# Four input transfers, the high products of two tiles first, and new orders with 60 idle products, in a fused two-layer attention and expert kernel

### Which function is being tuned?

```python
x = x + L0(_gn(x))                    # window attention on group-normed x (8x8 windows, shifted by 4)
t = _to_tokens(x)
t = t + _L1_attn_ref(_ln_t(t), w_qkv, w_out)          # causal attention, 16 heads of 16
t = t + _L1_ffn_ref(_ln_t(t), gate_w, gate_b, expert_w, expert_b)   # top 2 of 8 experts

def _gn(v, G=32, eps=1e-05):
    g = v.reshape(B_, H_, W_, G, C_ // G)
    m = jnp.mean(g, axis=(1, 2, 4), keepdims=True)
    s = jnp.var(g, axis=(1, 2, 4), keepdims=True)
    return ((g - m) / jnp.sqrt(s + eps)).reshape(v.shape)

# in L0, on the windows xw of the normed input:
q = (xw @ Wq.T).reshape(-1, N, HEADS, d).transpose(0, 2, 1, 3)
k = (xw @ Wk.T).reshape(-1, N, HEADS, d).transpose(0, 2, 1, 3)
v = (xw @ Wv.T + bv).reshape(-1, N, HEADS, d).transpose(0, 2, 1, 3)
qn = q / jnp.maximum(jnp.linalg.norm(q, axis=-1, keepdims=True), 1e-12)
kn = k / jnp.maximum(jnp.linalg.norm(k, axis=-1, keepdims=True), 1e-12)
```

### What does the change do?

- The first pair's input comes in four transfers (by half of the channels and by image) instead of two, and VectorE takes its statistics in the order image 0, image 1.
- ScalarE's group norm of the high parts is cut in two phases, image 0 (G2b) and image 1 (G2c); between them for pair 0 it copies the v weights' high parts (P2).
- Pair 0's tiles G3a and G3b first run all their high x high products; a new phase G3e then adds the products with low parts to both, and both are complete only there. Before, G3a alone put its high product first and finished before G3b.
- All three lists of orders are new, and the idle products stand ahead of other phases: 60 instead of 70. Two lie ahead of pair 1's first group mean and six ahead of tile G3c of pair 0, where there were none before.

The diff, with each list of orders cut to its first lines:

```diff
@@ -71,32 +71,32 @@
 ORDER = {engine: [(name, int(pair)) for name, pair in (item.split(".") for item in order.split())] for engine, order in {
     "tensor": """
-        G2a.0 G2b.0 G3a.0 G3b.0 G2a.1 G2b.1 T1.0 G3c.0 G3d.0 T2.0 G3a.1 G3b.1 G3c.1 G3d.1 T3.0 G4k.0 T6.0 G4q.0 M0.0 M1.0 Mr0.0
-        G4q.1 Ws1.0 M2.0 G4k.1 M0.1 M3.0 M1.1 Ws0.0 Mr0.1 Wv1.0 Mr1.0 M2.1 Wv0.0 Ws2.0 Ws3.0 B.0 M3.1 Ws0.1 Mr1.1 Wv2.0 Wv3.0 Ws3.1
-        Wt0.0 Wt1.0 Wt2.0 Wt3.0 Ws2.1 WOt0.0 Ws1.1 WOt1.0 WOp0.0 WOp1.0 Wv3.1 Wv2.1 Wv1.1 Wv0.1 Wt3.1 Wt2.1 Wt1.1 Wt0.1 L1t0.0
...
+        G2a.0 G2b.0 G3a.0 G3b.0 G3e.0 G2a.1 T1.0 G2b.1 T2.0 G3c.0 G3d.0 G3a.1 G3b.1 G3c.1 T3.0 G3d.1 G4q.0 T6.0 G4k.0 M0.0 M1.0
+        Mr0.0 G4q.1 Ws1.0 M2.0 G4k.1 Ws0.0 M0.1 M3.0 M1.1 Wv0.0 Mr1.0 M2.1 Ws2.0 Mr0.1 B.0 Wv1.0 Ws3.0 Ws0.1 M3.1 Wv3.0 Wt0.0 Mr1.1
+        Wt1.0 Ws3.1 Wv2.0 WOt0.0 Ws2.1 Wt3.0 Wt2.0 WOp0.0 WOt1.0 Ws1.1 Wv3.1 WOp1.0 Wv0.1 Wv1.1 Wv2.1 Wt1.1 Wt0.1 Wt3.1 Wt2.1 WOt0.1
...
     """,
     "scalar": """
-        G2b.0 P2.0 G3a.0 G3b.0 G2b.1 G3c.0 G3d.0 T2.0 G3a.1 G3n.0 G3b.1 T2x.0 G3c.1 G3d.1 G4k.0 G4q.0 G3n.1 G4o.0 Mr0.0 P4.0 G4q.1
-        Ws1.0 G4k.1 P3.0 Ws0.0 Wv1.0 Mr1.0 Mr0.1 Wv0.0 Ws2.0 Ws3.0 P6.0 G4o.1 Ws0.1 Mr1.1 Wv2.0 Wv3.0 Ws3.1 Ws2.1 WOt0.0 WOt1.0
-        Ws1.1 Wv3.1 Wv2.1 Wv1.1 L1n.0 Wv0.1 L1y.0 WOt1.1 L1t1.0 WOt0.1 L1t0.0 L1n.1 L2q.0 L1y.1 L1t0.1 L1t1.1 L2k.0 L2q.1 L2k.1
...
+        G2b.0 P2.0 G2c.0 G3a.0 G3b.0 T2.0 G2b.1 G2c.1 G3c.0 G3d.0 G3a.1 G3n.0 T2x.0 G3b.1 G3c.1 G3d.1 G4q.0 G4k.0 G3n.1 Mr0.0 P3.0
+        G4o.0 G4q.1 Ws1.0 G4k.1 Ws0.0 P4.0 G4o.1 Wv0.0 Mr1.0 Ws2.0 Mr0.1 P6.0 Wv1.0 Ws3.0 Ws0.1 Wv3.0 Mr1.1 Ws3.1 Wv2.0 WOt0.0 Ws2.1
+        WOt1.0 Ws1.1 Wv3.1 Wv0.1 Wv1.1 L1n.0 Wv2.1 L1y.0 WOt0.1 L1t0.0 WOt1.1 L1t1.0 L1n.1 L2q.0 L1y.1 L1t0.1 L1t1.1 L2k.0 L2q.1
...
     """,
     "vector": """
-        G1.0 G2a.0 G2b.0 P1h.0 P1.0 G3x0.0 P2.0 G1.1 G2a.1 G3x1.0 G2b.1 G3a.0 T1.0 G3x0.1 G3x1.1 G3b.0 G3c.0 G3d.0 G3n.0 T2.0 G3m.0
-        G3a.1 T3.0 G3b.1 G3c.1 G3d.1 T5.0 G4b.0 G3n.1 M0.0 M1.0 G3m.1 G4b.1 M2.0 Ws1.0 M0.1 M3.0 M1.1 Ws0.0 M2.1 Ws2.0 Ws3.0 B.0
-        M3.1 R.0 R.1 Ws0.1 Wt0.0 Wt2.0 Wt3.0 Wt1.0 Ws3.1 WOt0.0 Ws2.1 WOt1.0 Ws1.1 WOp0.0 WOp1.0 L1n.0 Wt3.1 Wt2.1 Wt0.1 Wt1.1
...
+        G1.0 G2a.0 G2b.0 P1h.0 P1.0 G3x0.0 P2.0 G1.1 G2a.1 T1.0 G3x1.0 G3a.0 G2b.1 G3b.0 G3x0.1 G3x1.1 T2.0 G3c.0 G3d.0 G3n.0 G3a.1
+        G3m.0 G3b.1 T3.0 G3c.1 G3d.1 G3n.1 G4b.0 T5.0 M0.0 M1.0 G3m.1 M2.0 G4b.1 Ws1.0 Ws0.0 M0.1 M3.0 M1.1 M2.1 Ws2.0 B.0 R.0 R.1
+        Ws3.0 M3.1 Wt0.0 Ws0.1 Wt1.0 Ws3.1 WOt0.0 Wt3.0 Wt2.0 Ws2.1 WOp0.0 WOt1.0 Ws1.1 WOp1.0 L1n.0 Wt0.1 Wt1.1 Wt3.1 Wt2.1 WOt0.1
...
     """,
     "gpsimd": """
@@ -108,7 +108,7 @@
-FILL = {("M0", 0): 7, ("M1", 0): 2, ("Mr0", 0): 7, ("G4q", 1): 5, ("Ws1", 0): 2, ("M0", 1): 5, ("M1", 1): 2, ("Ws1", 1): 1, ("Wt2", 1): 3, ("Wt1", 1): 1, ("WOt0", 1): 1, ("L2q", 0): 1, ("L2k", 0): 1, ("LM1a", 0): 6, ("LM2a", 0): 2, ("LM2a", 1): 5, ("LM1r", 0): 5, ("LM1b", 1): 6, ("S12", 0): 1, ("LT2", 0): 2, ("LT1", 1): 1, ("S23", 1): 2, ("LT2", 1): 2}
+FILL = {("G2a", 1): 2, ("G3c", 0): 6, ("G3b", 1): 1, ("T6", 0): 2, ("M0", 0): 4, ("Mr0", 0): 9, ("Ws1", 0): 2, ("M0", 1): 4, ("M3", 0): 3, ("Wv0", 0): 2, ("Mr1", 0): 2, ("Ws0", 1): 3, ("Wt2", 1): 1, ("L1t1", 0): 1, ("L2q", 0): 2, ("L1t0", 1): 3, ("LM1a", 0): 4, ("LM2c", 0): 1, ("S12", 0): 1, ("LM1b", 1): 2, ("V10", 0): 2, ("LM2r", 0): 2, ("LOt2", 1): 1}
 SPOT = {}
@@ -132,7 +132,7 @@
          "E2t": (1,), "E2s": (2,), "X0": (2,), "X1": (2,), "X2": (2,), "X3": (2,), "X4": (2,), "X5": (2,), "X6": (2,), "X7": (2,)}
 SIZES["B"] = (1,)
-FILLED_BY = {"V10": "V11", "V12": "V13", "V20": "V21", "V22": "V23"}
+FILLED_BY = {(f"V{blk}{m}", p): f"V{blk}{m + 1}" for blk in (1, 2) for m in (0, 2) for p in range(PAIRS)} | {("G3a", 0): "G3e", ("G3b", 0): "G3e"}
 BANKS = 8
@@ -153,7 +153,7 @@
             given[phase, p, k] = (b, begun[b], before)
             begun[b] += 1
             for m in range(b, b + size):
-                holder[m], until[m] = (phase, p, k), place[FILLED_BY.get(phase, phase), p]
+                holder[m], until[m] = (phase, p, k), place[FILLED_BY.get((phase, p), phase), p]
     return given
@@ -173,7 +173,7 @@
 PER = {
     "gn_mean": dict(G1=4), "gn_dev": dict(G2a=1), "gn_seed": dict(G2b=1), "gn_scale": dict(G2b=1),
-    "gn_norm": dict(G2b=4), "gn_y": dict(G3x0=2, G3x1=2), "xparts": dict(G3x0=1, G3x1=1),
+    "gn_norm": dict(G2b=2, G2c=2), "gn_y": dict(G3x0=2, G3x1=2), "xparts": dict(G3x0=1, G3x1=1),
     "qk_red": dict(G3a=1, G3b=1, G3c=1, G3d=1), "qk_ss": dict(G3n=1),
@@ -330,7 +330,7 @@
         S = {name: sem(name) for name in PER}
         identb_loaded, ident_loaded, avg_loaded, cpb_loaded, consts_loaded, later_loaded = (
             sem("identb_loaded"), sem("ident_loaded"), sem("avg_loaded"), sem("cpb_loaded"), sem("consts_loaded"), sem("later_loaded"))
-        x_first = [sem(f"x_first_{k}") for k in range(CT)]
+        x_first = [sem(f"x_first_{n}") for n in range(4)]
         x_second = sem("x_second")
         avg_made = sem("avg_made")
         xnat_loaded, res_ready, y_stored = ([sem(f"{name}_{p}") for p in range(PAIRS)] for name in ("xnat_loaded", "res_ready", "y_stored"))
@@ -369,7 +369,8 @@
         @block.sync
         def _(sp):
-            sp.dma_start(gn_c[0][:, 1], x_chan[0, 1]).then_inc(x_first[1], 16)
+            for img in range(2):
+                sp.dma_start(gn_c[0][:, 1, 256 * img:256 * img + 256], x_chan[0, 1, :, 256 * img:256 * img + 256]).then_inc(x_first[2 + img], 16)
             for n, (k, (a, b)) in enumerate(W_CHUNKS):
                 if n == 4:
                     sp.dma_start(gn_c[1][:], x_chan[1].rearrange("c p t -> p c t")).then_inc(x_second, 16)
@@ -442,7 +443,8 @@
         @block.scalar
         def _(act):
-            act.dma_start(gn_c[0][:, 0], x_chan[0, 0]).then_inc(x_first[0], 16)
+            for img in range(2):
+                act.dma_start(gn_c[0][:, 0, 256 * img:256 * img + 256], x_chan[0, 0, :, 256 * img:256 * img + 256]).then_inc(x_first[img], 16)
             act.preload_act_table_set("natural_log_exp_and_others")
             def rsqrt_seed(phase, i, val, mid, dst, seed, bias=None):
@@ -490,8 +492,11 @@
                     sm = sn["G1", i]
                     filled(act, "G2b", i)
                     rsqrt_seed("G2b", i, bank("G2b", i)[:, 0:NT], sm[:, 3], sm[:, 4], "gn_seed", eps[:])
+                if phase in ("G2b", "G2c"):
+                    sm = sn["G1", i]
                     wait(act, S["gn_scale"], at("gn_scale", "G2b", i, 1))
-                    for n in (0, 2, 1, 3):
+                    for n in (0, 2) if phase == "G2b" else (1, 3):
                         own = slice(256 * (n % 2), 256 * (n % 2) + 256)
                         act.activation(s_h[i][:, n // 2, own], gn_c[i][:, n // 2, own], ACT.Identity, bias=sm[:, 7, n:n + 1],
                                        scale=sm[:, 6, n:n + 1]).then_inc(S["gn_norm"], 1)
@@ -725,13 +730,13 @@
                 if phase == "G1":
                     own, st = mv["G1", i], st6[i]
-                    for k, n in enumerate(range(4)):
+                    for k, n in enumerate((0, 2, 1, 3)):
                         if i == 0:
-                            v.wait_ge(x_first[n // 2], 16)
+                            v.wait_ge(x_first[n], 16)
                         elif k == 0:
                             v.wait_ge(x_second, 16)
                         v.bn_stats(st[:, n, :], gn_c[i][:, n // 2, 256 * (n % 2):256 * (n % 2) + 256]).then_inc(v_step, 1)
-                    for k, n in enumerate(range(4)):
+                    for k, n in enumerate((0, 2, 1, 3)):
                         wait(v, v_step, at("v_step", "G1", i, k + 1))
                         v.bn_aggr(own[:, n, :], st[:, n, :]).then_inc(S["gn_mean"], 1)
                 if phase == "G2a":
@@ -761,7 +766,7 @@
                         v.tensor_scalar(gn_y[i][:, ct, own], gn_c[i][:, ct, own], sm[:, 6, n:n + 1], sm[:, 7, n:n + 1],
                                         ALU.mult, ALU.add).then_inc(S["gn_y"], 1)
                     wait(v, S["gn_y"], at("gn_y", phase, i, 2))
-                    wait(v, S["gn_norm"], at("gn_norm", "G2b", i, 2 * img + 2))
+                    wait(v, S["gn_norm"], at("gn_norm", ("G2b", "G2c")[img], i, 2))
                     v.tensor_tensor(s_l[i][:, :, own], gn_y[i][:, :, own], s_h[i][:, :, own].bitcast(F32),
                                     ALU.subtract).then_inc(S["xparts"], 1)
                 if phase in ("G3a", "G3b", "G3c", "G3d"):
@@ -954,31 +959,41 @@
                 for _ in range(FILL.get((phase, i), 0)):
                     pe.matmul(b[:, 0:512], identb[:], identb[:].unsqueeze(1).to_broadcast([P, 4, P]), start=True, stop=True)
-            def first_projection(phase, i):
-                qk, v = bank(phase, i)[:, 0:512], bank(phase, i)[:, 512:768]
-                (x_high, x_low), (qk_high, qk_low), (v_high, v_low) = tokens(i, 0, P), weights(W_CQK, W_CV), weights(W_CV, W_CO)
+            def first_high(phase, i):
```

(66 more changed lines are left out.)

6 lines of the change are left out of this document (4 added, 2 removed).

### What did one profiled run look like?

The page is one execution under the profiler, slowest core; times in us unless marked ns, Lnnn a source line. Parts: engine busy times, 40 slices in busy tenths (PEclk is TensorE's granted clock), DMA queues, the critical chain, the costliest instruction groups (busy, mean ns, idle before and its releaser), DMA issues. The chain is left out here.

```text
span 255.0 us, 8442 instructions; the slowest of 8 cores (248.9 to 255.0 us)
## 1 busy us (share of the span) xinstructions
PE 219.8 (86%) x3664; PEld 165.7 (65%) x3664; DVE 158.3 (62%) x340; ACT 114.1 (45%) x202; POOL 22.2 (9%) x32
## 2 busy tenths in 40 slices
...
DMA packets 6467, 9.04 MB, mean 35 GB/s; under 512 B 1508, under 2 KB 4896, under 8 KB 6176
## 3 DMA queue, kind: packets, MB, share of 16 engines
...
q0 software_dynamic: 160, 0.02, 0.5%
q10 hardware_dynamic: 144, 0.26, 0.3%
...
## 5 line engine op out<-in xcount | busy, mean ns | idle before, releaser
L932 PE MATMUL ps<-w_h,s_h 128*128 128x512 f32 (+1 forms) x140 | 50.0, 357 | 1.4 <-issue 0.5
L932 PE MATMUL ps<-w_h,s_l 128*128 128x512 f32 (+1 forms) x140 | 48.5, 346 | 0.0
L932 PE MATMUL ps<-w_l,s_h 128*128 128x512 f32 (+1 forms) x140 | 48.5, 346 | 0.0
L673 DVE SCALAR_TENSOR_TENSOR res<-ps,gates,res 128x256 f32<-128x256 f32 x64 | 30.6, 483 | 5.2 <-PE ps L932 1.7
L856 DVE TENSOR_REDUCE lm<-ps 128x4 bf16<-128x1024 f32 (+1 forms) x24 | 27.7, 1215 | 8.2 <-PE ps L1197 8.1
L932 PEld LDWEIGHTS ps<-w_h,s_h 128*128 128x128 f32 x140 | 26.7, 191 | 6.6 <-issue 1.9
L932 PEld LDWEIGHTS ps<-w_h,s_l 128*128 128x128 f32 x140 | 26.9, 192 | 3.4
L932 PEld LDWEIGHTS ps<-w_l,s_h 128*128 128x128 f32 x140 | 26.9, 192 | 3.1
L589 ACT ACTIVATE probs<-ps 128x768 f32<-128x768 f32 x32 | 23.8, 812 | 10.0 <-PE ps L1232 10.0
L432 POOL TENSOR_TENSOR w_l<-w_raw,w_h 128x512 fp32r<-128x512 f32 (+1 forms) x14 | 16.3, 1189 | 121.0 <-ACT w_h L470 105.1
L955 PE MATMUL ps<-identb 128*128 128x512 bf16 x70 | 19.6, 391 | 1.7 <-DVE cm L808 0.8
...
## 6 DMA issues: line engine op xcount, KB each, us to landing
...
```

What stands on the lines that cost most here:

```text
L673: v.scalar_tensor_tensor(res[i][:, t, :], bank(phase, i)[:, D * k:D * k + D], gates[i][:, 4, t, e:e + 1], res[i][:, t, :], ALU.mult, ALU.a ...
L932: o = pe.matmul(dst, lhs[a](k), rhs[b](k), start=n == 0, stop=n == len(terms) - 1)
```

### How fast was the old version?

| | |
|---|---|
| time, median of 3 runs | 254.71 us (254.5 to 254.97) |
| profiled execution | 256.8 us, span of its slowest core 255.0 us |
| spans of the 8 cores | 248.9, 252.4, 252.7, 255.0, 249.8, 255.0, 253.7, 250.7 us |
| mean granted TensorE clock of the 8 cores | 0.945, 0.939, 0.926, 0.939, 0.939, 0.933, 0.939, 0.929 |
| busy on the slowest core | TensorE 219.8 us (86%), VectorE 158.3 (62%), ScalarE 114.1 (45%) |

### Faster or slower?

New time over old: 0.9707, so faster.

The kernel after takes 247.9 us in the median of 4 runs (246.91 to 248.31), where the kernel before took 254.84 us on the same chip: a ratio of 0.9707, 95% interval 0.9651 to 0.9763. That is 6.9 us by the medians, against 2.1 us forecast, and lies under the range given. A few executions ran slow, as a rule with one die at a lower clock; ratios and median cores leave them out, medians of the time do not.

A forecast was written before the change was run, and what follows sets the result against it. TensorE was taken to wait for the input's norm, then alternate with ScalarE, with clock drops early and in the window attention; 0.4 - 1.5 - 0.5 - 0.5 = -2.1 us, from 254.7 to 252.6 us, range 249.2 to 256.6.

The forecast's parts named there:

- the early dip: Clock falls from 21 to 27 us, after TensorE's gaps; eight idle products fill these and keep it up: 1.5 us gained.
- later first tile: First two tiles: the first completes about 1 us after 16.2 us, so ScalarE starts emptying later: +0.4 us.
- ten idle products fewer: On TensorE, 3.9 us less busy time, mostly in waits, counted as 0.5 us gained.
- new order of the window attention: Window attention, clock at 0.50 for over ten microseconds: shorter slow stretch, 0.5 us gained, the least certain term.
- The way to the other side: Later fillers removed leave gaps, window attention's slow stretch grows some 6 us, early dip stays: about 257 us; slower 0.26.

### Why the forecast had the direction right and the size wrong

The forecast was 2.1 us faster, 252.6 us, from one large term (the early dip of the clock, 1.5 us) and small ones. Measured were 6.9 us. The main cause of the measured outcome is no single edit: three parts each give a quarter to a half, and the last one, the window attention's new order, gives it only together with the rest. With the new front alone (transfers, split norm, merged high products, early orders and idle products) the kernel ran at 0.9867 of the kernel before; with the new tail added to it at 0.9783; with the new window attention as well, which is the kernel after, at 0.9707. Of 254.8 us these are 3.4, 2.1 and 1.9 us, together 7.5 by the ratios where the medians say 6.9. The spans of the median core say the same with less noise: 250.8, 247.8, 245.3 and 243.6 us. The front's share is clear of its interval; those of the two other steps in the time are not, since 0.9783 has an interval from 0.9704 to 0.9862.

| part | forecast, us | measured, us |
|---|---|---|
| front: input (no price), later first tile +0.4, early dip -1.5 | -1.1 | -3.4 |
| tail: ten idle products fewer -0.5, new order (no price) | -0.5 | -2.1 |
| new order of the window attention | -0.5 | -1.9 |

**The step that failed is the price of the new orders.** The forecast gave 0.5 us to the window attention's and nothing to the tail's, which with its idle products gave 2.1 us; and it let the front's gain end where the front ends. With the same window orders behind it the window attention took 55.8 us behind the new front and 57.9 behind the old one with the early input, while the new front itself was only 0.8 us shorter in the median of the cores.

**The input was left out of the sum without a reason, but is a small part of the miss.** The forecast named four transfers but gave them no price, though on the slowest core the wait for the input stood ahead of everything else: the group mean started at 8.54 us. It starts at 5.49 us on the slowest core now, and on no core after 6.9 us where one had started at 10.5. That compares a core with late input before and one with early input now: on the cores with early input the group mean came only 0.6 us sooner, at 5.5 instead of 6.1 us. Before, all four statistics (1.41 us together) ran behind the last landing (6.69 us), now two (0.75 us, behind 4.29); and on these two cores a 128 KB transfer landed in 2.9 us where one of 256 KB took 5.9. Yet the price is not the 3 us of the timeline. The four transfers alone made the kernel before 0.2% faster (interval 0.9948 to 1.0008, which holds no change); taken back from the kernel after they cost 0.74%, 1.5 us by the medians, with overlapping intervals, so that the two values differ is not shown. Nor is it shown where the early start is lost: with the four transfers alone it was still there at the first window scores (33.0 us behind the group mean, 32.9 before).

**The merged tiles complete the first tile about 1 us later, which adds 0.4 us. The delay was right; that it costs time is not seen.** On the slowest core ScalarE's first copy came 1.2 us later behind the first product, TensorE finished both tiles 0.65 us sooner (0.6 forecast), and ScalarE had emptied both 0.4 us later. But this does not carry on: without the eight early idle products the third tile starts 7.9 us behind the first product on five of eight cores, where it was 8.15 before, and by the first window scores the new front is ahead, 30.5 us behind the group mean on the cores without a dip (31.2 on one), where the old front's undipped cores take 31.4. It is the eight idle products that push the third tile to 8.35 us and more.

**The early dip costs 1.5 us and goes away.** Right in size and outcome: cores with the dip take 1.6 us longer to the first window scores than cores without, and none of the 8 cores of the kernel after has it. The reason given holds as well: with the eight idle products none of 32 cores dipped in the four kernels traced with the new front, and without them 4 of 8 did. But not all of it is gained. The old front's cores did not all dip (26 of 40 in five traces), and where a core would not dip the eight products cost it 0.6 us. Without them the time rose by only 0.3 us, well inside its interval.

**Ten idle products fewer save 0.5 us, since they lie mostly in waits. This step failed in sign.** The ten are a balance: 16 fewer in the tail, 5 fewer in the window attention, 11 more in the front. (Nor are they 3.9 us of busy time. They overlap, and 70 of them are 19.6 us busy on the page before, so ten are 2.8; the eight early ones take 2.1 us of the 3 forecast.) With 16 fewer in the tail and its orders kept, the kernel got slower, 1.0119. They do lie in waits, of TensorE on VectorE, but they keep the clock: without them it was at 0.64, 0.50 and 0.72 in three windows of 3 us, where it had been at 1.00, and the tail took 1.6 us longer. The new tail has just as few and takes 146.8 to 148.1 us in five kernels instead of 149.5 to 149.7, and what differs then is its order and the places of the 18. It begins the second layer's scores 18.2 us after its first maxima instead of 26.3, so real products stand between those that wait for VectorE's long reductions. So the tail's gain belongs to the order, in which 18 products do better than 34 did in the old one; which of its moves does it was not tried. The clock is not as safe in it: it fell on 30 of 40 cores, which cost 1.2 us or more in the kernel after, and on none of 24 with the old order, the old window attention ahead of it and the 34. That TensorE's busy time fell by the idle products' 2.7 us is a consequence, not the gain.

**The new order of the window attention gives 0.5 us. This term was mis-sized, and is not a constant.** Alone on the old front and ahead of the old tail it cost 1.05%. The reason given, a shorter slow stretch, came true there (mean clock 0.84 instead of 0.75) and bought nothing: the window attention was hardly shorter (58.6 us, 58.9 before), and where it joins the old tail TensorE got a new wait of 1.3 us, behind which the clock fell to about half for 3 us on 5 of 8 cores. With the new front and tail it gave 0.76%, about 1.9 us in the time; on the median core and one chip the kernel without it was 1.0 and 1.2 us longer than two kernels that have it (one with two input transfers, one without the eight early idle products). In the three traces with it between the new front and tail the window attention took 54.5, 54.5 and 56.5 us, in the one without it 56.2.

**The way to the other side, gaps for want of idle products,** is a true mechanism, as the 16 products fewer show, though in the tail and not in the window attention, where the forecast had it. It did not come about as a loss because the orders were changed along with them.

The Trainium skill, TensorE: Matmul & The Clock Gate, section "What's actually happening", says that the throttled state is the default and that activity releases it. The trace agrees: the granted clock was 0.50 behind 3 us in which TensorE was busy 1.22 us, and stayed at 1.00 where it had been busy 2.35 us at the same place in the kernel with the new front alone.

What stays open: why the new front shortens a window attention whose orders it does not touch, and how much of the last two steps is the meeting of parts and how much is noise. The new front and window attention ahead of the old tail were not tried.
